# Linear attention stage of a two-layer kernel: queries spread by ScalarE within half the partitions, low halves read from PSUM, row moments one step sooner, semaphore clears on five engines

**Profiler page.** How to read it: one execution, slowest core, us unless ns; L and a number is a source line. 1 busy time by engine, 2 the same in 40 slices (tenths; PEclk the granted TensorE clock), 3 DMA queues, 4 the chain that set the end, 5 groups by cost and what they waited for, 6 DMA issues and landing times. The chain is left out here.

```text
span 2866.7 us, 45969 instructions
## 1 busy us (share of the span) xinstructions
PE 2499.7 (87%) x15592; PEld 2147.5 (75%) x15592; DVE 1951.8 (68%) x4669; ACT 1291.7 (45%) x2864; POOL 438.2 (15%) x379
## 2 busy tenths in 40 slices
PE   5999999999999999999959998468877887649997
PEld 3898989889898998989947777335555555538886
DVE  5777777776777777777666766456666665338997
ACT  2555555555555555555523332234344444235553
POOL 4700000000000000000012232224333333220000
PEclk8999999999999999999979999779898999869999
DMA  4311111121111111111020101200000000021111
GB/s 142 126 52 69 51 49 70 44 75 51 65 54 51 68 51 71 48 46 67 37 83 25 48 24 40 95 10 23 18 28 28 28 28 17 17 90 32 49 34 41
DMA packets 82835, 146.45 MB, mean 51 GB/s; under 512 B 6288, under 2 KB 60064, under 8 KB 82096
## 3 DMA queue, kind: packets, MB, share of 16 engines
q1 hardware_dynamic: 80176, 136.76, 13.4%
q0 software_dynamic: 2560, 8.39, 0.9%
HBM read 61.15 MB, written 16.88 MB: 27 GB/s over the span
## 5 line engine op out<-in xcount | busy, mean ns | idle before, releaser
L591 ACT ACTIVATE att_probs<-att_probs,att_neg_top 128x128 f32<-128x128 f32 (+3 forms) x512 | 283.9, 556 | 287.0 <-DVE att_neg_top L681 283.2
L681 DVE CUSTOM_DVE_ANT_0 att_probs<-att_work,keep_causal 128x128 f32<-128x128 f32 (+3 forms) x512 | 229.9, 488 | 100.6 <-PE att_work L66 88.0
L789 POOL TENSOR_TENSOR moe_weightsl<-moe_raw,moe_weightsh 128x2048 fp32r<-128x2048 f32 x2 | 9.6, 4822 | 1332.1 <-ACT moe_weightsh L773 1332.1
L64 PE MATMUL att_proj<-att_hTh,att_staged 128*128 128x512 f32 x512 | 200.6, 392 | 8.2 <-DVE att_hTl L71 7.0
L71 DVE TENSOR_TENSOR att_probs_tl<-att_work,att_probs_th 128x384 fp32r<-128x384 f32 (+1 forms) x384 | 205.9, 591 | 0.8 <-ACT att_probs_th L603 0.8
L66 PE MATMUL att_proj<-att_hTh,att_staged 128*128 128x512 f32 x512 | 201.2, 393 | 0.0
L65 PE MATMUL att_proj<-att_hTl,att_staged 128*128 128x512 f32 x512 | 200.9, 392 | 0.0
L571 ACT ACTIVATE att_qkTh<-att_proj 128x512 fp32r<-128x512 f32 x256 | 149.1, 588 | 89.3 <-PE att_proj L66 89.3
L482 PE MATMUL att_work<-keep_ident,att_probs 128*128 128x128 f32 x1280 | 164.6, 276 | 17.6 <-DVE att_probs L689 17.6
L603 ACT ACTIVATE att_probs_th<-att_work 128x384 fp32r<-128x384 f32 (+1 forms) x384 | 174.0, 533 | 11.6 <-PE att_work L482 11.5
L64 PE MATMUL att_work<-att_qkTh 128*128 128x128 f32 (+3 forms) x512 | 166.2, 325 | 14.0 <-DVE att_qkTl L71 11.8
(11 more groups left out here) (357 smaller groups left out, 7439.0 us busy)
## 6 DMA issues: line engine op xcount, KB each, us to landing
att_staged<-att_w_qk SPq DMA_DIRECT2D x128, 512.0 KB, 2.9
att_x_in<-in_x_dram SPq DMA_DIRECT2D x8, 512.0 KB, 5.4
att_raw<-in_wqk_dram POOLq DMA_DIRECT2D x16, 256.0 KB, 3.3
att_x_res<-in_x_dram SPq DMA_DIRECT2D x8, 512.0 KB, 4.8
x<-att_raw SPq DMA_DIRECT2D x8, 512.0 KB, 3.3
moe_x<-x SPq DMA_DIRECT2D x8, 512.0 KB, 5.3
moe_residual<-x SPq DMA_DIRECT2D x8, 512.0 KB, 4.6
x<-moe_y SPq DMA_DIRECT2D x8, 512.0 KB, 3.2
```

The source lines that it names most:

```text
L64: nc.tensor.matmul(out, still[0], moving[0], start=start, stop=False, **kw)
L591: nc.scalar.activation(row, row, ACT.Exp, bias=neg_top[:, i:i + 1], scale=-1.0, accum_out=total[:, i:i + 1]).then_inc(exp_done.sem, 1)
L681: nc.vector.tensor_tensor_reduce(out=probs[:, off[i]:off[i + 1]], in0=work[:, bank, col:col + n], in1=keep["causal"][:, S - n:S], scale=-s ...
L789: self.nc.gpsimd.tensor_tensor(self.halves[1][:, at], self.raw[:, at], self.halves[0][:, at].bitcast(F32), ALU.subtract).then_inc(self.rea ...
```

**Timings so far.**

| | value |
|---|---|
| time, median of 3 | 2874.93 us |
| profiled execution, its own time | 2868.27 us |
| span of its trace | 2866.7 us |
| mean granted TensorE clock | 0.938 of full speed |
| busy, share of span: TensorE / VectorE / ScalarE / GpSimd | 87% / 68% / 45% / 15% |
| GLA stage, first GpSimd instruction | at 1840.14 us |
| GLA stage, first and last start of the per-head outputs (L1690), eight batches | 1918.1 and 2386.2 us |
| 2075 to 2150 us (inside the GLA stage), TensorE busy | 59.86 of 75 us |
| same stretch, VectorE / ScalarE / GpSimd busy | 47.79 / 29.75 / 28.26 us |

**Computes.**

```python
h = rmsnorm(x, norm1_w)                      # x: layer norm of x2, scaled and shifted
q = split(h @ wq, HK) * HK ** (-0.5)
k = split(h @ wk, HK)
v = split(h @ wv, HV)
g = split(log_sigmoid(h @ gk_w1 @ gk_w2 + gk_b) / GATE_NORM, HK)
def step(S, inp):                            # one chunk, all heads
    qc, kc, vc, gc = inp
    b = cumsum(gc, axis=-2)
    qe = qc * exp(b)
    A = einsum('bhik,bhjk->bhij', qe, kc * exp(-b)) * mask
    o = einsum('bhck,bhkv->bhcv', qe, S) + einsum('bhij,bhjv->bhiv', A, vc)
    bl = b[:, :, -1:, :]
    S = exp(bl[:, :, 0, :])[..., None] * S + einsum('bhck,bhcv->bhkv', kc * exp(bl - b), vc)
    return (S, o)
o = rmsnorm(o, gnorm_w) * gate * sigmoid(gate)     # gate = h @ wg
x = x + o @ wo
h2 = rmsnorm(x, ffn_norm_w)
out = x + (silu(h2 @ w_gate) * (h2 @ w_up)) @ w_down
```

**Modification.**

- Stage end: five engines clear a fifth of the semaphores each.
- The head mask covers four heads, made for each half of the partitions. ScalarE spreads the queries of a whole batch in four activations with the mask's column as scale, at the end of the step before. The chunk products then contract over 64 partitions at a time, in two groups for a batch where there were four, and VectorE masks each group in one instruction of 1024 columns.
- The first state update moves to the step before, behind the turned keys.
- `whole`/`turned` are gone: VectorE takes the low half as PSUM times norm column minus high half, in two instructions. The low-rank product runs as three fp32r products, its weight split with the others.
- Row moments of a batch are taken at the end of the step before; its root and normalized rows come behind the first hidden column.
- The output is multiplied by the gate from PSUM, half by half beside ScalarE's squares, and by the root afterwards.
- The last sum moves from GpSimd to VectorE. Only the second lane waits for GpSimd's weight halves before it writes its area, and GpSimd starts on these after the first batch's rows.

```diff
         with self.nc.Block() as block:
-            @block.sync
-            def _(sp):
-                for s in self.sems:
-                    sp.sem_clear(s)
+            def clear(part):
+                def run(eng):
+                    for s in self.sems[part::5]:
+                        eng.sem_clear(s)
+                return run
+
+            for n, engine in enumerate((block.sync, block.gpsimd, block.scalar, block.vector, block.tensor)):
+                engine(clear(n))
...
-            def spread_queries(ln, i, t):
-
-                if t == 0:
-                    pool.wait_ge(ln.qk_used.sem, ln.qk_used.done(i))
-                if t >= 2:
-
-                    pool.wait_ge(ln.a_done.sem, ln.a_done.after(i, t - 1))
-                for c in range(2):
-                    at = slice(t * P + c * chunk, t * P + (c + 1) * chunk)
-                    src = ln.qe[:, at].rearrange("p (o n) -> p o n", o=1).to_broadcast([P, heads, chunk])
-                    own = own_head[:].rearrange("p (h o) -> p h o", o=1).to_broadcast([P, heads, chunk])
-                    ins = nc.gpsimd.tensor_tensor(ln.qx[t % 2][:, c], src, own, ALU.mult)
-                ins.then_inc(ln.qx_done.sem, 1)
...
-            def last_sum(ln, i):
-                pool.wait_ge(ln.sum_done.sem, ln.sum_done.done(i))
-                pool.wait_ge(ln.x_loaded.sem, ln.x_loaded.done(i))
-                gate = ln.gate[:].to_broadcast([P, TILES, D])
-                nc.gpsimd.tensor_tensor(ln.t1[:], ln.t1[:], gate, ALU.mult).then_inc(ln.plink.sem, 1)
-                pool.wait_ge(ln.plink.sem, ln.plink.done(i))
-                nc.gpsimd.tensor_tensor(ln.t1[:], ln.t1[:], ln.x[:], ALU.add).then_inc(ln.y_done.sem, 1)
-
+            pool.wait_ge(lanes[0].hn_done.sem, lanes[0].hn_done.done(0))
             w.split_low_by_pool(pool)
 
-            for now, back, coming in steps():
-                if now:
-                    for t in range(TILES):
-                        spread_queries(*now, t)
-                        if back and t >= 2:
-                            act_low(*back, t - 2)
-                elif back:
-                    for c in range(2):
-                        act_low(*back, c)
+            for now, back, coming, later in steps():
                 if back:
-                    act_low(*back, 2)
+                    act_low(*back, 0)
                 if coming:
                     scale_rows(*coming)
                 if back:
-                    act_low(*back, 3)
+                    act_low(*back, 1)
                 if coming:
                     shift_rows(*coming)
                 if back:
-                    for c in range(4, ki):
-                        act_low(*back, c)
+                    act_low(*back, 2)
                 if now:
                     scale_gate(*now)
                 if back:
-                    last_sum(*back)
+                    for c in range(3, ki):
+                        act_low(*back, c)
...
             def low_rank(ln, i):
-                pe.wait_ge(ln.whole_done.sem, ln.whole_done.after(i, 1))
-                pe.wait_ge(ln.ht_high.sem, ln.ht_high.after(i, 1))
+                pe.wait_ge(ln.ht_ready.sem, ln.ht_ready.after(i, 1))
+                pe.wait_ge(w.ready, w.count("gk_w1"))
                 for k in range(KD):
-                    mm = nc.tensor.matmul(ln.X[0:rank, 0, :], low1[:, k, :], ln.turned[:, k, :], start=(k == 0), stop=(k == KD - 1))
+                    mm = products(nc, ln.X[0:rank, 0, :], w.part("gk_w1", k * rank, (k + 1) * rank),
+                                  (ln.hT[0][:, k, :], ln.hT[1][:, k, :]), k == 0, k == KD - 1)
                 mm.then_inc(ln.low_done.sem, 1)
...
-            def chunk_products(ln, i, t):
-                pe.wait_ge(ln.qx_done.sem, ln.qx_done.after(i, t + 1))
-                if t >= 2:
-                    pe.wait_ge(ln.a_used.sem, ln.a_used.after(i, t - 1))
-                elif t == 1:
+            def chunk_products(ln, i, n):
+
+
+                if n == 0:
+                    pe.wait_ge(ln.qx_done.sem, ln.qx_done.done(i))
                     pe.wait_ge(ln.kd_copied.sem, ln.kd_copied.done(i))
-                for c in range(2):
-                    at = slice(t * P + c * chunk, t * P + (c + 1) * chunk)
-                    mm = nc.tensor.matmul(ln.X[c * chunk:(c + 1) * chunk, 1 - t % 2, :], ln.ke[:, at],
-                                          ln.qx[t % 2][:, c].rearrange("p h n -> p (h n)"), start=True, stop=True, skip_group_check=True)
+                else:
+                    pe.wait_ge(ln.a_used.sem, ln.a_used.after(i, n))
+                half = P // 2
+                for t in (2 * n, 2 * n + 1):
+                    for c in range(2):
+                        at = slice(t * P + c * chunk, t * P + (c + 1) * chunk)
+                        for a in range(2):
+                            on = slice(a * half, (a + 1) * half)
+                            mm = nc.tensor.matmul(ln.X[c * chunk:(c + 1) * chunk, a, t % 2 * 256:(t % 2 + 1) * 256], ln.ke[on, at],
+                                                  ln.qx[on, 2 * t + c].rearrange("p h n -> p (h n)"), start=True, stop=True, skip_group_check=True)
                 mm.then_inc(ln.a_done.sem, 1)
...
-                between = {0: [(chunk_products, 0), (state_updates, 0)], 1: [(chunk_products, 1)], 2: [(state_updates, 1)],
-                           3: [(chunk_products, 2)], 4: [(chunk_products, 3)]}
+                between = {0: [(chunk_products, 0)], 1: [(state_updates, 1)], 2: [(chunk_products, 1)]}
...
                     keys_by_token(*coming)
+                    state_updates(*coming, 0)
                 if now:
                     inputs(*now, now[0].h2_done)
...
-            def whole(ln, i, n):
+            def high_half(ln, i, n):
 
                 act.wait_ge(ln.in_psum.sem, ln.in_psum.after(i, n))
-                out = ln.turned if n == 1 else ln.whole
-                for k in range(KD):
-                    ins = nc.scalar.activation(out[:, k, :], ln.X[:, k, :], ACT.Copy, scale=norm_cols[:, n // 2, k:k + 1])
-                ins.then_inc(ln.whole_done.sem, 1)
                 for k in range(KD):
                     ins = nc.scalar.activation(ln.hT[0][:, k, :], ln.X[:, k, :], ACT.Copy, scale=norm_cols[:, n // 2, k:k + 1])
                 ins.then_inc(ln.ht_high.sem, 1)
...
+            def spread_queries(ln, i):
+
+
+                act.wait_ge(ln.qk_used.sem, ln.qk_used.done(i))
+                src = ln.qe.rearrange("p (c n) -> p c n", c=chunks)
+                for h in range(heads // 2):
+                    ins = nc.scalar.activation(ln.qx[:, :, h, :], src, ACT.Copy, scale=own_head[:, h:h + 1])
+                ins.then_inc(ln.qx_done.sem, 1)
+
             def head_squares(ln, i):
                 act.wait_ge(ln.o_done.sem, ln.o_done.done(i))
-                nc.scalar.activation(ln.t2[:].rearrange("p (w n) -> p w n", w=2), ln.Y[:], ACT.Square).then_inc(ln.sq2.sem, 1)
+                for w in range(2):
+                    if w == 1:
+                        act.wait_ge(ln.o_used.sem, ln.o_used.after(i, 1))
+                    nc.scalar.activation(ln.t2[:, w * 512:(w + 1) * 512], ln.Y[:, w, :], ACT.Square).then_inc(ln.sq2.sem, 1)
...
                 if coming:
                     values_gates(*coming, 3)
                     copy_keys(*coming)
+                    spread_queries(*coming)
                 if now:
-                    whole(*now, 3)
+                    high_half(*now, 3)
...
             def low_half(ln, i, n):
-                src = ln.turned if n == 1 else ln.whole
-                dve.wait_ge(ln.whole_done.sem, ln.whole_done.after(i, n))
                 dve.wait_ge(ln.ht_high.sem, ln.ht_high.after(i, n))
-                low(nc, ln.hT[1][:], src, ln.hT[0][:]).then_inc(ln.ht_ready.sem, 1)
+                for k in range(KD):
+                    ins = nc.vector.scalar_tensor_tensor(ln.hT[1][:, k, :], ln.X[:, k, :], norm_cols[:, n - 1, k:k + 1],
+                                                         ln.hT[0][:, k, :].bitcast(F32), ALU.mult, ALU.subtract)
+                ins.then_inc(ln.ht_ready.sem, 1)
...
-            def gated(ln, i):
+            def by_gate(ln, i):
 
                 dve.wait_ge(ln.y_stored.sem, ln.y_stored.before(i, 16))
+                dve.wait_ge(ln.gs_done.sem, ln.gs_done.done(i))
+                dve.wait_ge(ln.o_done.sem, ln.o_done.done(i))
+                for w in (1, 0):
+                    if w == 0:
+                        dve.wait_ge(ln.sq2.sem, ln.sq2.after(i, 1))
+                    t = slice(2 * w, 2 * w + 2)
+                    nc.vector.tensor_tensor(ln.t1[:, t, :], ln.Yt[:, t, :], ln.gs[:, t, :], ALU.mult).then_inc(ln.o_used.sem, 1)
+
+            def by_root(ln, i):
+                dve.wait_ge(ln.o_used.sem, ln.o_used.done(i))
                 t1 = ln.t1[:].rearrange("p t d -> p (t d)").rearrange("p (a v) -> p a v", v=hv)
```

(122 more changed lines are left out.)

44 lines of the change are left out of this document (16 added, 28 removed).

**Estimate beforehand.** The prediction took a GLA step as bound by TensorE plus the hand-overs around it. Seven steps' 28 us, the first step's 8 and the clears' 8 summed to 44 us: 2831 us, 2802 to 2857 us for 8 in 10.

**Outcome.** The kernel now needs 3.6% less time.

| | before | after |
|---|---|---|
| time, median of 4, timed side by side | 2879.25 us | 2780.18 us |
| lowest to highest | 2874.16 to 2892.94 us | 2772.61 to 2780.76 us |
| span of the trace | 2866.7 us | 2778.1 us |
| GLA stage, first GpSimd instruction to first load of the last stage | 697.0 us | 599.3 us |
| of it, up to the first per-head output | 78.0 us | 67.6 us |

The ratio is 0.9643, 95% interval 0.9603 to 0.9682: 3.6% faster. In the traces the GLA stage with the gap behind it is 97.7 us shorter, about the whole difference. The stages ahead of it ended 9.7 us later in the profiled execution after (the expert stage, which no kernel here touches, scatters from run to run: 282 to 291 us from its first store to its last over eight traces), and the last stage took 329 to 330 us in both.

A forecast was written before the change was run, and what follows sets the result against it.

The forecast's parts named there:

- This wait stays: TensorE's wait for the turned rows behind the second norm, 5.0 us a batch, was to remain.
- The sum of a step: All gains in a full GLA step together: 4 us a step, 28 us over seven full steps.
- The step's length: Per-head outputs of eight batches spread over 468 us, taken as about 67 us a GLA step.
- The first step: First GLA step: spreads drop from 9 us on GpSimd to 2.4 on ScalarE, no wait for weight halves; 8 us.
- Low halves from PSUM: Behind the second norm's wait, two copies fewer on ScalarE save about 1.2 us a step.
- Output gate: In each GLA step, the output gate hidden beside the squares gives another 1 us.
- Chunk products: They hold TensorE 5 us a batch; half the columns and array quarters side by side take off 1 to 2 us.
- Moments sooner, hidden columns: TensorE's 5.6 us waits for hidden columns: earlier moments and GpSimd without spreads return 2 to 3 us a step.
- The last sum inside a wait of VectorE: VectorE gets the last sum, 2.4 us a batch, mostly inside a wait it already has.
- Clears: Between stages, shorter semaphore clearing was expected to give 8 us back over all stages.
- The rival: VectorE, with last sum and half-wise PSUM reads, bounds TensorE; steps grow 3 us, ending at 2888 us; slower given 0.03.

**Why the prediction was wrong.**

The main cause of the measured outcome: the spread of the queries no longer runs on GpSimd beside VectorE's root behind the second norm. In the kernel before, VectorE's first four instructions of that root took 3.53 us in place of 0.66 us while GpSimd spread; TensorE waited 35.0 us in seven steps for the rows behind them and now waits 2.3. With the spread alone put back on GpSimd, the kernel after took 2801.57 us in place of 2780.18, 21.4 us longer by the medians and 18.1 us by the ratios to the kernel before, and its seven steps 28.9 us more, of the 77.8 us won there; with the spread cut to an eighth (the products of seven heads left out), the kernel before became 29.9 us faster and the wait for the rows fell from 35.0 to 15.4 us. This is the largest part that a run isolates, not the whole.

The prediction said 2831 us, 44 us faster; it came to 2780 us, 99 us faster than the kernel before timed beside it, a ratio of 0.9643 (0.9603 to 0.9682). The direction was right, the forecast gain less than half of the measured one.

- **"This wait stays" was the step that failed.** I took TensorE's 5.0 us a step behind the second norm for VectorE's own chain and gave only 1.2 us a step back, for the copies behind it. It was GpSimd's work that stretched the chain: of the wait's 35.0 us in seven steps 2.3 are left, and 20.1 us of it came back with the spread alone. The durations would have told it. In the root's refinement the instruction at L221 took 299 ns on average before where the one at L222, of the same operation and size, took 162 ns:

```profile
L221 DVE SCALAR_TENSOR_TENSOR gla_rms_tmp<-gla_rms_tmp,gla_rms_v 128x4 f32<-128x4 f32 x41 | 12.3, 299 | 1.4
...
L222 DVE SCALAR_TENSOR_TENSOR gla_rms_root<-gla_rms_tmp,gla_rms_root 128x4 f32<-128x4 f32 x41 | 6.7, 162 | 1.4
```

- **The sum of a step.** The gains that I named, 2 to 3, 1.2, 1 and 1 to 2 us, make 5.2 to 7.2 us a step. I took 4 without saying what the last sum on VectorE takes off. A step became 11.1 us shorter.
- **The clock was left out.** TensorE's clock in the stretch behind that wait, before (stretches view: length, busy us, clock after the five engines):

```profile
2182.00:2187.00 5.00, 4.42 (x16) 2.40 (x18) 0.52 (x2) 2.42 (x4) 0.46 (x1) 0.50 0.00 0
```

  and at the same work after:

```profile
2144.00:2148.00 4.00, 2.55 (x29) 1.40 (x26) 3.30 (x14) 3.78 (x6) 0.00 (x0) 1.00 0.00 0
```

  At 0.50 it runs at 1.2 GHz, at 1.00 at 2.4 GHz; the wait ahead of the first was 5.0 us, ahead of the second 0.3 us. The turned rows and outputs took 387 ns a matmul before and 280 ns after, 8.9 us over seven steps. The Trainium skill (TensorE: Matmul & The Clock Gate, What's actually happening) says that the throttled state is the default and activity releases it; these rows agree. With the spread put back on GpSimd, TensorE was busy 15.2 us longer and idle 13.7 us longer. But with the spread cut to an eighth in the kernel before, its idle time in seven steps fell by 24.3 us and its busy time rose by 1.8, the clock 0.92 for 0.91. So the clock is no fixed price on a wait, and what of the 31.0 us less busy time is the clock's was not taken apart: the chunk products alone have 20.1 of them, with shorter products and a higher clock together.
- **The step's length.** I took 67 us from a view cut at 2400 us; it was 77.0 us. That moved little: a fifth of 67 us is 13.4 us of idle TensorE time a step, and 14.1 us were measured.
- **The first step: 8 us forecast, 10.4 us measured up to the first output, for another reason.** I gave it to the spread and to a wait of the first batch for the low halves of the weights, which GpSimd subtracts. But cutting the spread to an eighth gave 1.9 us there. VectorE's timeline before and GpSimd's beside it:

```profile
1857.36 10.71 DVE L1940 TENSOR_SCALAR gla_area<-gla_pre,gla_rms_root 128x256 f32<-128x256 f32 x4
```

```profile
1857.22 10.44 POOL L789 TENSOR_TENSOR gla_weightsl<-gla_area,gla_weightsh 128x1536 fp32r<-128x1536 f32 x3 [14.16 <-ACT gla_weightsh L773]
```

  VectorE after:

```profile
1867.50 1.14 DVE L1935 TENSOR_SCALAR gla_area<-gla_pre,gla_rms_root 128x256 f32<-128x256 f32 x4
```

  With the line that makes GpSimd begin its weight halves behind these rows they take 9.6 us less: VectorE was held, as in the steps. This is read from the two traces; no run undoes that line, and the rest of the 10.4 us was not taken apart.
- **Low halves from PSUM, 1.2 us a step: within what is known.** With ScalarE's copies put back the time was 5.5 us longer by the ratios and 10.4 us by the medians, 0.8 to 1.5 us a step. Seven steps of its slowest execution, the profiled one, were 21 us longer.
- **Output gate, 1 us a step: too small.** TensorE's wait for it fell from 17.0 to 1.7 us, 2.2 us a step. About 1 us of that goes with a second hold: before, VectorE's small instruction behind the head sums (L2022) took 1165 ns on average, with GpSimd's last sum beside it (at 2157.73 us 1.30 us, while GpSimd ran until 2159.00), and it takes 181 ns now. With the last sum back on GpSimd it stayed short, since the gate's product now stands ahead of it. No run undoes the gate's new place alone.
- **Chunk products, 1 to 2 us a step: too small in length, their worth open.** They fell by 2.9 us a batch. Issued twice in the kernel after, 13.0 us more of them in seven steps, the time was 2777.66 us, 2.5 us below it by the medians and 5.8 us above by the ratios. So at the end their length counted for little; what the shorter products gave from the kernel before on, no run shows.
- **Moments sooner, hidden columns: 2 to 3 us a step was too much.** That wait fell by 12.9 us in seven steps, but the one for the low halves grew by 7.3 us. With the moments put back inside the step the time stayed at 2780.85 us. The 22.3 us that I called the largest wait to go is also the row of the weight loads: the matmuls' own wait in the same stretch was 17.2 us, less than the 20.0 us behind the second norm.
- **The last sum inside a wait of VectorE: right as far as tried.** With the spread on GpSimd, moving the last sum back there too left the seven steps at 490.1 us for 490.4.
- **Clears, 8 us: right.** From the last store of a stage to the first load or instruction of the next it was 9.0, 6.3, 6.2 and 10.9 us and is 8.6, 4.8, 4.8 and 6.5 us, 7.7 us in all; 4.4 us of it behind the GLA stage.
- **The rival, that VectorE with more work becomes the engine that TensorE waits for and each step grows by 3 us, did not come about.** VectorE's busy time in seven steps is the same (325.65 and 324.09 us): the last sum added 14.7 us, and the spread back on GpSimd makes it 20.2 us longer than now.

What stays open: of the 77.8 us in the seven steps, the spread has 28.9, the copies 5 to 21 and the moments up to 4.7. The remaining 23 to 39 us stand beside the output gate's shorter wait, the shorter chunk products and the clock, and were not taken apart. The parts need not add up either, since each was undone with the others in place.

**What to carry to other kernels.**

Before you call a wait a chain of its own engine, compare the duration of its small instructions with the shortest of the same form: one of 0.16 us that takes 1 us beside a GpSimd instruction is not a chain but a hold, and moving or delaying the GpSimd work removes it. Look at TensorE's busy time beside its wait: when the wait came back the same work took 15.2 us longer, but when a wait of 19.6 us went from the kernel before it took no less. And where TensorE has idle time in every step, shorter matmuls may be worth little; to find out, issue them twice, and compare several executions, as one can differ from the next by more than the effect.

**What the runs showed of the hardware.**

- A VectorE instruction on four columns that reads SBUF was held to the end of a running GpSimd instruction, and with GpSimd's instructions back to back (1.04 us each) four VectorE instructions in a row were held, each by one: 0.63, 0.97, 0.96 and 0.97 us. A VectorE instruction with one of its two inputs in PSUM was not: in the kernel before the masking of the chunk products (L1992) took 0.68 us at 2212.56 us, 0.25 us into a GpSimd instruction of 2.57 us, and 0.68 us at 2217.74 us with GpSimd idle. The Trainium skill (SBUF — State Buffer, Who interferes with whom) says that VectorE with two SBUF inputs, or in a two-port mode, and GpSimd contend for a shared pair of ports, and the second to issue blocks until the first is done; the rows agree. Whether the held instructions with one input ran in such a mode, no run shows.
- It holds long instructions too: four of 128x256 took 10.71 us beside 10.44 us of GpSimd, 1.14 us alone. In the states of a step, beside GpSimd's scaled and shifted rows, the hold is still there and has grown: their mean is 1172 ns a piece, was 940 ns, and the shortest takes 477 ns. That is 9.7 us more in seven steps.
- The mean granted clock differs between executions of one kernel, and the time with it. With ScalarE's copies put back, five executions took 2786.26 to 2801.64 us at 0.950 to 0.942, and in the slowest of them the five middle steps had 0.93, 0.98, 1.00, 0.93 and 0.93.
